# A decoder kernel in three interleaved chains: ScalarE takes both halves of the experts' inner layer, and the orders are made anew

## The chip, the cores and the metric

One NeuronCore of a Trainium2 chip runs the whole program. The metric is the device time of one execution in microseconds (us); a figure for a kernel is the median of several executions. Engines: TensorE (PE in the rows, its weight loads PEld), VectorE (DVE), ScalarE (ACT), GpSimd (POOL), SyncE (SP), which issues the transfers.

## What is computed

Two decoder layers on x of 128 sequences x 64 positions x 128 channels: a Mamba-2 block, a pointer cross attention, a quantised feed-forward net, a self attention with a convolution between its two passes, a second cross attention, and a mixture of eight experts. Only the last one is touched:

```python
def _L1_ffn_ref(x, gate_W, W1, b1, W2, b2):        # 8 experts, top 2, 128 -> 256 -> 128
    logits = x_flat @ gate_W
    gates = jax.nn.softmax(logits, axis=-1)
    tk_g, tk_i = jax.lax.top_k(gates, TOP_K)
    ...
    out = x_flat
    for e in range(E):
        h = jax.nn.relu(x_flat @ W1[e] + b1[e])
        out = out + cw[:, e:e + 1] * (h @ W2[e] + b2[e])
```

Every expert is computed for every token, so nothing depends on the gates but the weights of the sum.

## The kernel before

**Tiles and groups.** The 128 sequences are cut into 16 groups of 8 (512 tokens, T = 4 tiles of 128). The work on a group is cut into three chains, `chain_a` (Mamba, pointer attention, quantised net), `chain_b` (self attention) and `chain_c` (second attention and experts), each with its own PSUM banks PA, PB and PC. While chain A works on group g, B works on g - 1 and C on g - 2.

**Steps and orders.** On each engine a chain is a generator that stops at labels (A28, B14, X5 and so on). A string per engine says whose next piece is issued: in `ORDER["tensor"]` each letter issues the next piece of chain A, B or C on TensorE. The strings are constants. `ORDER["vector"]` and its siblings are used 14 times, once a round; the `fill_` strings lead in, the `drain_` strings lead out, and ahead of them and behind them group 0's chain A (the head) and group 15's chain C (the tail) run alone. So each engine's queue is fixed, and semaphores alone settle when a piece starts. `WARM` gives, piece by piece, how many surplus products of 512 columns TensorE issues ahead of it in the head, the fill, the drain and the tail, whose results nobody reads; there are none in the 14 rounds.

**The experts.** Step E02 takes the gate logits and the inner products of expert 0, and X0 to X7 follow. `up(e)` computes the 256 hidden units of expert e as two halves of 128, three products of 512 columns each (high and low parts of fp16), into PC[:, 0] and PC[:, 1] (L1912 to L1914). ScalarE takes half 0 through bias and ReLU into `hid[:, e % 2, 0]` (L1455), VectorE half 1 into `hid[:, e % 2, 1]` (L1231, an add and a max). The first piece of X{e} on TensorE is `up(e + 1)`, the second the outer product of expert e: 16 products of 128 columns into PC[:, 2] (L1940), which wait for both halves and for VectorE's last sum. VectorE adds the result into `acc` with the token's weight in four instructions (L1244). The inner products of the next expert wait, half by half, until the bank has been read. `hid` has two places, so a half of expert e waits for the outer product of expert e - 2.

**Around them.** The experts run beside the quantised net of chain A: A28 is the layer norm's last step, the rounding to xq and its transposes (L1679, copied by ScalarE to xqT); A29 the first product and, on VectorE, scale and bias into `hb` (L1019), then Gelu on ScalarE; A30 the maxima (L1024, four) and ScalarE's scaling (L1367, four); A31 the rounding (L1030), the transposes (L1695), ScalarE's copies and the second product (L1701); A32 the new residual xB (L1039). A00 and A02 are the next group's statistics, GpSimd's inverse root and the transposes of h (L798, L1546). Chain B has per tile B14 (scores and maxima L1070, shift), B15 (transposed scores, exponentials L1398) and B16 (weighing with the values L1807, reciprocal rc, product cx).

Of the kernel before, what the change touches and what calls it, by code (L numbers as in the profile page):

```python
# [10 lines left out]
ALU = mybir.AluOpType  # L11
ACT = mybir.ActivationFunctionType
# [12 lines left out]
E = 8  # L25
# [16 lines left out]


ORDER = {
    "pool": "BCAAABAABACCAAAA",
    "vector": ("AACBABCBAAABCAABCAABABCACCCABABACCCBBCCCAABCABCBBACBCCBCCBABCCACACCABCBCCAACCABCCABAAAACAC"
               "AAAAAACCBAABABCC"),
    "scalar": ("BAAABACBAABABCAABBCCCBABACCBACBCCBABCCAABAACBCCBBCBBBAABBCABACBCACCABABCCACBBCAAACAABBAAAA"
               "ACCA"),
    "tensor": ("BABABCABABCBBCABCAABBABCCBCABCBABBCCBCABABCBCCABABACBCCBCBCBBCAABBABCCBBABCCBACBCCCBCCBABC"  # L50
               "ACBCBCBCAABAACABCBCCBCAAAAAAAACCAC"),
    "fill_pool": "ABAABAABAAAAAA",
    "fill_vector": "ABBABBBABAABAAAABAABAABABAAABBAABAABBBBBAABABAAABABAAAAAAAAAAABABAAABBBC",
    "fill_scalar": "BABBBBBBAAAAAABAAABBAABABBAAABAABBABABBBBBAABBAAABABABAAAABAAAAABBCA",
    "fill_tensor": ("BABBBBABBABAABBABABABABABBABBBABAABABABBABABBABBBABABBBBBAABBAAABAABBAAAAABAAABBBACC"),
    "drain_pool": "BCBBCC",
    "drain_vector": "CBBCBCBCBCCCCBBCCCBBCCCBBCCCCBCCCBBBCBCCBCCBCBCCCBCBCBCCBCCCBC",
    "drain_scalar": "BBCCBBBCBCBCCCBCBCCBBCCBBCCCBCBCBCBCCBBBCBBBBCCBCBCBBCBCB",
    "drain_tensor": ("BBBCBBCCCBBBCCBCBCBCBCCBBBCBCCBBCBBCCBCCBCBCBCBCCBBCCBBBCBCBCBCBCBCBCBCBCBBBCBCCBBCBCC"),
}  # L60

WARM = {
    "head": "910006000870130000240020000390100000",
    "fill": "000024100002003800000011002003000000002000000000000003080125062000108010000000311000",
    "drain": "00000404200010002250000022000002001000000081000020000000000000000000000000220000100000",
    "tail": "009400401937025036040160611000000000000000",
}


# [33 lines left out]
def program(nc, a, out, groups=GROUPS):  # L103
    ctx = ExitStack()
    with ctx:
# [8 lines left out]
        PC = ctx.enter_context(nc.psum_tensor("PC", [P, 3, 512], fp32))  # L114
# [236 lines left out]
        def sig(name):  # L351

            if name not in s:
                s[name] = sem(name)
            return s[name]
# [299 lines left out]
        def _(v):  # L655
# [451 lines left out]
            def chain_c(i):  # L1107
# [115 lines left out]
                for e in range(E + 1):  # L1223
                    yield f"X{e}"
                    if e == 0:
                        v.wait_ge(sig("xh_ready"), i * T + T)
                    if e < E:
                        v.wait_ge(sig("w1_ps"), i * 16 + 2 * e + 2)
                        if e >= 2:
                            v.wait_ge(sig("w2_ps"), i * 8 + e - 1)  # L1230
                        v.tensor_scalar(hid[:, e % 2, 1, :], PC[:, 1, :], mb1[:, 2 * e + 1:2 * e + 2], 0.0, ALU.add,  # L1231
                                        ALU.max).then_inc(sig("hid_dve"), 1)
                    if e < E:
                        yield f"X{e}"
                    if e == 0:
                        v.wait_ge(sig("b2_ps"), i + 1)
                        v.tensor_tensor(acc[:, :, :], acc[:, :, :], PC[:, 2, :].rearrange("p (t d) -> p t d", t=T),
                                        ALU.add).then_inc(sig("acc"), 1)
                    else:
                        v.wait_ge(sig("w2_ps"), i * 8 + e)  # L1240
                        for t in range(T):
                            if t == 0:
                                v.wait_ge(sig("acc"), i * 8 + e)
                            ins = v.scalar_tensor_tensor(acc[:, t, :], PC[:, 2, t * P:t * P + P], cwt[:, t, e - 1:e],  # L1244
                                                         acc[:, t, :], ALU.mult, ALU.add)
                            if e == E:
                                ins.then_inc(sig("out_ready"), 1)
                        if e < E:
                            ins.then_inc(sig("acc"), 1)
# [15 lines left out]
        def _(act):  # L1265
# [143 lines left out]
            def chain_c(i):  # L1409
# [40 lines left out]
                for e in range(E):  # L1450
                    yield f"X{e}"
                    act.wait_ge(sig("w1_ps"), i * 16 + 2 * e + 1)
                    if e >= 2:
                        act.wait_ge(sig("w2_ps"), i * 8 + e - 1)
                    act.activation(hid[:, e % 2, 0, :], PC[:, 0, :], ACT.Relu, bias=mb1[:, 2 * e:2 * e + 1]).then_inc(sig("hid_act"), 1)  # L1455

            head = chain_a(0)
            until(head, "A11")
# [14 lines left out]
        def _(pe):  # L1473
# [337 lines left out]
            def chain_c(i):  # L1811
# [95 lines left out]
                def up(e):  # L1907
                    for c_ in range(2):
                        if e >= 1:
                            pe.wait_ge(sig(("hid_act", "hid_dve")[c_]), i * 8 + e)  # L1910
                        hi, lo = mw1h[:, e, P * c_:P * c_ + P], mw1l[:, e, P * c_:P * c_ + P]
                        mm(PC[:, c_, :], hi, bhh[:, :], start=True, stop=False)  # L1912
                        mm(PC[:, c_, :], hi, bhl[:, :], start=False, stop=False)
# [15 lines left out]
                for e in range(E):  # L1929
# [2 lines left out]
                        up(e + 1)  # L1932
                    yield f"X{e}"

                    pe.wait_ge(sig("hid_act"), i * 8 + e + 1)
                    pe.wait_ge(sig("hid_dve"), i * 8 + e + 1)
                    pe.wait_ge(sig("acc"), i * 8 + e + 1)
                    for t in range(T):
                        for c_ in range(2):
# [45 lines left out]
```

## Time and profile before

| | |
|---|---|
| median of 3 runs | 2473.92 us (2468.55 to 2475.32) |
| the profiled execution | 2470.88 us |
| its span, first to last instruction | 2469.1 us |
| busy: TensorE, VectorE, ScalarE, GpSimd | 87%, 77%, 46%, 19% of the span |
| one round (stores from 403.65 to 2262.45, 13 rounds) | 143.0 us |
| mean granted TensorE clock | 0.941 of full speed |

The page sums over the whole span, so it does not say which engine holds up which stage. The rounds are read from a table of stretches, cut at the stores; what ends a wait, from the waits of one engine; and who is late in a stretch, from the engines' instructions in order of time. In these a line is: start us, us until the last one has ended, engine, line, operation, output and inputs, count, and in brackets the idle time ahead of it and what ended it. Neighbouring instructions overlap at their ends, so what one of them adds is best read as the distance between two starts.

### The profile page before, as it was taken

The numbers are of one execution on the slowest core, as the hardware profiler recorded it, in microseconds if no ns is written. First come the engines' busy times: TensorE is split into PE (matmuls) and PEld (weight loads), VectorE is DVE, ScalarE is ACT, GpSimd is POOL, SyncE is SP. The second block draws the span as 40 slices with busy tenths as digits, with TensorE's granted clock in tenths as the row PEclk, the third lists the DMA queues.
The fourth block names the chain that finished last, engine by engine and source line by source line (L and its number), as shares of the span: only waits on it lengthen the run. The fifth ranks groups of instructions, "written<-read, shape, count | busy, mean of one in ns | idle before, by whom it ended". The sixth has DMA issues, their size and how long they took to land.

```text
span 2469.1 us, 71668 instructions
## 1 busy us (share of the span) xinstructions
PE 2138.6 (87%) x30636; PEld 1576.1 (64%) x30652; DVE 1900.0 (77%) x6078; ACT 1140.0 (46%) x2019; POOL 457.2 (19%) x948
## 2 busy tenths in 40 slices
PE   4477898898989899898989989898988989898887
PEld 2345676666667666666767666676666667666655
DVE  5456778787887878788788878878787888877654
ACT  2244545445454544545455544545454454544322
POOL 3121212121121212112121211212121121211000
PEclk8799899898999989899999989999998999999999
DMA  4000000000000000000000000000000000000000
GB/s 114 7 5 8 2 15 6 15 6 8 9 6 15 6 15 6 9 8 6 15 6 15 6 10 7 6 15 6 15 6 11 6 7 15 6 4 6 5 6 5
DMA packets 64046, 27.39 MB, mean 11 GB/s; under 512 B 32600, under 2 KB 62624, under 8 KB 63728
## 3 DMA queue, kind: packets, MB, share of 16 engines
q1 hardware_dynamic: 61568, 22.35, 3.6%
q8 instruction: 241, 3.95, 0.7%
q10 hardware_dynamic: 2160, 0.45, 0.1%
q14 instruction: 77, 0.63, 0.1%
HBM read 18.60 MB, written 4.19 MB: 9 GB/s over the span
## 4 chain that ended last, share of the span: by engine, by line
PE 55%; DVE 26%; ACT 10%; issue 5%; POOL 2%; SPq 1%; DMA 0%; DVEq 0%; POOLq 0%
PE PC L1940 6%; PE PB L1807 4%; PE PA L1627 3%; DVE acc L1244 3%; PE PB L1752 3%; PE PA L1632 2%; DVE nmx L1070 2%; PE PA L1613 2%; PE PC L1807 2%; PE PB L1743 2%; PE PB L1774 2%; ACT room_seg L1367 2%; PE PB L1793 2%; PE PC L1912 2%; PE PC L1819 2%
## 5 line engine op out<-in xcount | busy, mean ns | idle before, releaser
L1940 PE MATMUL PC<-mw,room_hidden 128*128 128x128 f32 x2048 | 258.2, 279 | 4.1 <-ACT room_hidden L1455 2.5
L1940 PEld LDWEIGHTS PC<-mw,room_hidden 128*128 128x128 f32 x2048 | 239.6, 192 | 17.3 <-issue 7.7
L554 POOL TENSOR_TENSOR rs<-var,mhalf 128x8 f32<-128x8 f32 (+1 forms) x64 | 75.6, 1182 | 868.5 <-DVE var L794 340.9
L1070 DVE TENSOR_REDUCE nmx<-PB 128x16 f32<-128x1024 f32 x128 | 156.3, 1221 | 71.2 <-PE PB L1752 71.2
L1398 ACT ACTIVATE room_turn<-PB 128x512 f32<-128x512 f32 x256 | 138.6, 594 | 101.3 <-PE PB L1774 100.6
L1807 PEld LDWEIGHTS PB<-Vx,room_turn 128*64 128x64 f32 x4096 | 137.3, 144 | 67.9 <-ACT room_turn L1398 40.5
L1807 PE MATMUL PB<-Vx,room_turn 128*64 128x54 f32 x4096 | 154.2, 231 | 14.9 <-ACT room_turn L1398 14.8
L1244 DVE SCALAR_TENSOR_TENSOR acc<-PC,cwt,acc 128x128 f32<-128x128 f32 x512 | 143.3, 342 | 19.9 <-PE PC L1940 19.9
L1455 ACT ACTIVATE room_hidden<-PC,mb 128x512 f32<-128x512 f32 x128 | 87.6, 684 | 127.3 <-PE PC L1914 127.3
L1276 ACT ACTIVATE room_cturn<-PC 128x512 f32<-128x512 f32 x128 | 69.4, 594 | 128.1 <-PE PC L1880 127.2
L1090 DVE RECIPROCAL rc<-PB 128x16 f32<-128x16 f32 x128 | 32.6, 255 | 112.3 <-PE PB L1807 112.1
L1752 PEld LDWEIGHTS PB<-room_keys 32*64 32x64 f16 x4096 | 66.2, 105 | 73.5 <-issue 54.7
L601 POOL TENSOR_TENSOR prod<-O,sc 128x192 f32<-128x192 f32 x128 | 63.1, 528 | 243.5 <-DVE sc L974 243.5
L1394 ACT ACTIVATE shift<-PB 16x256 bf16<-16x256 bf16 x128 | 47.9, 374 | 127.1 <-PE PB L1758 125.2
L1276 ACT ACTIVATE bhT<-PC 128x512 f32<-128x512 f32 x64 | 38.2, 597 | 147.7 <-PE PC L1825 87.1
L1436 ACT ACTIVATE room_prob<-room_prob 128x512 f32<-128x512 f32 x128 | 77.7, 628 | 57.3 <-DVE room_prob L1152 57.1
L1774 PE MATMUL PB<-room_keys 32*64 32x64 f16 x4096 | 99.1, 203 | 4.5
L554 POOL TENSOR_TENSOR brs<-bvar,mhalf 128x4 f32<-128x4 f32 x32 | 32.2, 1007 | 379.3 <-DVE bvar L1114 379.3
L1743 PE MATMUL PB<-causalb,identb 128*128 128x512 bf16 x256 | 77.2, 383 | 27.6 <-DVE cx L1092 12.6
L1764 PE MATMUL PB<-shift,pick 80*128 80x256 bf16 x512 | 83.8, 289 | 19.9 <-ACT shift L1394 19.8
L1774 PEld LDWEIGHTS PB<-room_keys 32*64 32x64 f16 x4096 | 69.7, 111 | 49.0 <-issue 29.8
L1752 PE MATMUL PB<-room_keys 32*64 32x64 f16 x4096 | 94.7, 197 | 4.6
(373 smaller groups left out, 5530.2 us busy)
## 6 DMA issues: line engine op xcount, KB each, us to landing
xin<-in_x_dram SPq DMA_DIRECT2D x16, 256.0 KB, 3.2
ctxn<-in_ctx_dram SPq DMA_DIRECT2D x16, 256.0 KB, 2.8
out_dram<-acc SPq DMA_DIRECT2D x16, 256.0 KB, 2.3
idsb<-in_itok_BxS_dram SPq DMA_DIRECT2D x32, 64.0 KB, 2.7
maskE<-in_mask_Bx1xSxS_ff_dram SPq DMA_DIRECT2D x16, 128.0 KB, 2.3
room_cturn<-in_L_ffn_W_dram SPq DMA_DIRECT2D x1, 1024.0 KB
room_hidden<-in_L_ffn_W_dram SPq DMA_DIRECT2D x2, 256.0 KB
w_in<-in_L_attn_W_in_dram ACTq DMA_DIRECT2D x1, 274.0 KB, 3.5
```

The costliest lines, as they stand in the source:

```text
L554: pool.tensor_tensor(dst, src, mhalf[:, 0:k], ALU.pow).then_inc(sig(done), 1)
L1070: v.tensor_reduce(nmx[:, t % 2, :], PB[:, :, :].rearrange("p k (a s) -> p (k a) s", s=S), AX.X, ALU.max, negate=True).then_inc(sig("shift_ ...
L1244: ins = v.scalar_tensor_tensor(acc[:, t, :], PC[:, 2, t * P:t * P + P], cwt[:, t, e - 1:e], acc[:, t, :], ALU.mult, ALU.add)
L1276: act.activation(dst, src, ACT.Copy).then_inc(sig(done), 1)
L1398: act.activation(PT[:, t % 2, q, :, :].rearrange("p a s -> p (a s)"), PB[:, q, :], ACT.Exp).then_inc(sig("PT_ready"), 1)
L1455: act.activation(hid[:, e % 2, 0, :], PC[:, 0, :], ACT.Relu, bias=mb1[:, 2 * e:2 * e + 1]).then_inc(sig("hid_act"), 1)
L1743: mm(PB[:, q, :], identb[:, :], causalb[:, :].unsqueeze(1).broadcast_to([P, 8, S]), start=True, stop=False, skip_group_check=True)
L1752: ins = mm(PB[S * b:S * b + S, j % 2, at:at + S], augT[rows_, t, 0, c_, S * b:S * b + S], augT[rows_, t, 1, c_, S * b:S * b + S], start=Fa ...
L1764: mm(PB[:, j % 2, at:at + 256], pick[:, j, :], shift[:, t % 2, :], start=(j < 2), stop=False, skip_group_check=True)
L1774: ins = mm(PB[S * h2:S * h2 + S, j % 2, at:at + S], augT[rows_, t, 1, 2 * cc + h2, S * b:S * b + S], augT[rows_, t, 0, 2 * cc + h2, S * b: ...
L1807: ins = mm(dst[S * b:S * b + S, VW * a_:VW * a_ + 3 * VW], src[:, t % 2, j % 2, 2 * (j // 2) + cc, S * b:S * b + S], vals[:, at:at + 3 * V ...
L1940: ins = mm(PC[:, 2, tile(t)], hid[:, e % 2, c_, tile(t)], mw2[:, 2 * e + c_, :], start=(c_ == 0), stop=(c_ == 1))
```

## The change

VectorE's half of `hid` goes to ScalarE, behind ScalarE's own. Both halves now wait at ScalarE; the two semaphores are renamed `hid_one` and `hid_two`. VectorE's pieces stay as many as before, the first piece of X0 to X7 being empty but for the wait on `xh_ready` in X0.

```diff
@@ chain_c, VectorE @@
                     if e < E:
-                        v.wait_ge(sig("w1_ps"), i * 16 + 2 * e + 2)
-                        if e >= 2:
-                            v.wait_ge(sig("w2_ps"), i * 8 + e - 1)
-                        v.tensor_scalar(hid[:, e % 2, 1, :], PC[:, 1, :], mb1[:, 2 * e + 1:2 * e + 2], 0.0, ALU.add,
-                                        ALU.max).then_inc(sig("hid_dve"), 1)
-                    if e < E:
                         yield f"X{e}"
@@ chain_c, ScalarE @@
-                    act.activation(hid[:, e % 2, 0, :], PC[:, 0, :], ACT.Relu, bias=mb1[:, 2 * e:2 * e + 1]).then_inc(sig("hid_act"), 1)
+                    act.activation(hid[:, e % 2, 0, :], PC[:, 0, :], ACT.Relu, bias=mb1[:, 2 * e:2 * e + 1]).then_inc(sig("hid_one"), 1)
+                    act.wait_ge(sig("w1_ps"), i * 16 + 2 * e + 2)
+                    act.activation(hid[:, e % 2, 1, :], PC[:, 1, :], ACT.Relu,
+                                   bias=mb1[:, 2 * e + 1:2 * e + 2]).then_inc(sig("hid_two"), 1)
@@ chain_c, TensorE @@
-                            pe.wait_ge(sig(("hid_act", "hid_dve")[c_]), i * 8 + e)
+                            pe.wait_ge(sig(("hid_one", "hid_two")[c_]), i * 8 + e)
...
-                    pe.wait_ge(sig("hid_act"), i * 8 + e + 1)
-                    pe.wait_ge(sig("hid_dve"), i * 8 + e + 1)
+                    pe.wait_ge(sig("hid_one"), i * 8 + e + 1)
+                    pe.wait_ge(sig("hid_two"), i * 8 + e + 1)
```

All twelve strings of `ORDER` and the four of `WARM` are replaced. A round's strings keep their length and their count of each letter; the rounds begin at a slightly other piece, so that the fill issues 8 more pieces on VectorE and 3 more on TensorE, and the drain 5 and 2 fewer. Written out as labels, the two orders of a round agree in most places. Those that differ and that the text below speaks of (u is `up`, w the outer product, s the transposes of the shift; .n the tile; X5u is `up(6)`):

```
TensorE before  X4u B16.2 X4w A28 A29.0 B14.3 A29.1 A29.2 X5u A29.3 B15s.3 X5w B15.3 X6u X6w B16.3 A31.. X7w C1 A02 C1
TensorE after   X4u B15.2 X4w X5u A28 B16.2 A29.0 A29.1 A29.2 B14.3 X5w B15s.3 A29.3 B15.3 X6u X6w B16.3 A31.. X7w C1 A02 C1
VectorE before  A28 B16.2 X5h X5a A29.0 B14.3 A29.1 A29.2 A29.3 A30.0 X6h A30.1 X6a A30.2 A30.3 A31.. X7h X7a B16.3 A32
VectorE after   A28 X5h X5a B16.2 X6h A29.0 A29.1 B14.3 X6a A29.2 X7h A29.3 A30.0 A30.1 A30.2 A30.3 A31.. X7a B16.3 A32
ScalarE before  X5 A28 A29.0 A29.1 X6 A29.2 A29.3 B14.3 B15.3 A30 A31.. X7
ScalarE after   X4 B14.2 X5 B15.2 A28 A29.0 X6 B14.3 A29.1 A29.2 A29.3 B15.3 A30 A31.. X7
TensorE before  B12 C2 B13.0 B13.1 C2 A18 A19        after  B12 A18 C2 B13.0 B13.1 C2 A19
TensorE before  A15.1 B15s.3 A15.2 B15.3 A15.3 B25.2 after  A15.1 A15.2 B15s.3 B25.2 B15.3 A15.3   (B15 of the first pass, B05)
```

(X5h on VectorE is the piece that held hid and is now empty; X5a is the sum into `acc` of the expert before, number 4.) The strings of `WARM` hold 242 surplus products before (56 in the head, 71 in the fill, 43 in the drain, 72 in the tail) and 253 after (62, 90, 32, 69).

## Rows read from the trace of the kernel before

**Rows 1.** The page, part 1: busy us (share of span), instructions
```profile
PE 2138.6 (87%) x30636; PEld 1576.1 (64%) x30652; DVE 1900.0 (77%) x6078; ACT 1140.0 (46%) x2019; POOL 457.2 (19%) x948
```

**Rows 2.** Table of stretches: us, then each engine's busy us, granted clock, DMA
```profile
548.00:694.00 146.00, 130.91 (x1899) 98.74 (x1900) 117.44 (x376) 71.23 (x127) 27.86 (x58) 0.93 0.04 9
...
1265.00:1405.00 140.00, 126.14 (x1900) 95.20 (x1900) 116.64 (x375) 70.91 (x127) 28.06 (x58) 0.96 0.04 9
...
2264.00:2375.00 111.00, 99.18 (x1608) 71.34 (x1607) 66.72 (x189) 40.98 (x78) 7.07 (x14) 1.00 0.02 5
...
490.00:523.00 33.00, 32.71 (x487) 24.64 (x486) 28.26 (x104) 10.60 (x21) 6.63 (x13) 1.00 0.01 2
```

**Rows 3.** SyncE in order of time (start us, us): two stores, thirteen apart
```profile
403.65 0.39 SPq L507 DMA_DIRECT2D out_dram<-acc  x1
...
2262.45 0.38 SPq L507 DMA_DIRECT2D out_dram<-acc  x1
```

**Rows 4.** TensorE's waits over twelve rounds, 403 to 2120: us, times, longest
```profile
PE PA L1546 <- DVE h L798: 27.7, 12, 2.3
...
PE PB L1743 <- ACT xqT L1276: 8.4, 12, 0.7
...
PE PC L1940 <- ACT room_hidden L1455: 2.1, 12, 0.2
```

**Rows 5.** Instructions by line and form: count, busy us, mean ns, idle before
```profile
L1231 DVE TENSOR_SCALAR room_hidden<-PC,mb 128x512 f32<-128x512 f32 x128 | 95.3, 745 | 3.1 <-PE PC L1914 2.7 <-issue 0.3
...
L1455 ACT ACTIVATE room_hidden<-PC,mb 128x512 f32<-128x512 f32 x128 | 87.6, 684 | 127.3 <-PE PC L1914 127.3
```

**Rows 6.** VectorE in order of time, experts 5 to 7 of one round
```profile
523.26 0.74 DVE L1231 TENSOR_SCALAR room_hidden<-PC,mb 128x512 f32<-128x512 f32 x1
...
530.38 0.68 DVE L1024 TENSOR_REDUCE amx<-room_seg 128x1 f32<-128x512 f32 x1
530.98 1.12 DVE L1244 SCALAR_TENSOR_TENSOR acc<-PC,cwt,acc 128x128 f32<-128x128 f32 x4
...
536.99 0.74 DVE L1231 TENSOR_SCALAR room_hidden<-PC,mb 128x512 f32<-128x512 f32 x1
...
539.17 1.12 DVE L1039 SCALAR_TENSOR_TENSOR xB<-PA,asc,xb 128x128 f32<-128x128 f32 x4
```

**Rows 7.** TensorE in order of time, the same round
```profile
475.18 1.14 PE L1807 MATMUL PC<-cVx,room_cturn 128*64 128x54 f32 x32 [0.30 <-ACT room_cturn L1276]
...
520.00 1.15 PE L1807 MATMUL PB<-Vx,room_turn 128*64 128x54 f32 x32
...
522.96 0.39 PE L1679 MATMUL PA<-identb,xq 128*128 128x128 bf16 x4
...
538.11 0.84 PE L1701 MATMUL PA<-f2T,room_chan 128*128 128x128 bf16 x8
...
543.93 1.25 PE L1546 MATMUL PA<-ident,h 128*128 128x128 f32 x4 [2.31 <-DVE h L798]
```

**Rows 8.** ScalarE in order of time, the same stretch
```profile
534.05 2.56 ACT L1367 ACTIVATE room_seg<-room_seg,ainv 128x512 f32<-128x512 f32 x4 [1.07 <-DVE ainv L1006]
...
537.67 0.83 ACT L1276 ACTIVATE room_chan<-PA 128x256 f32<-128x256 f32 x2 [0.44 <-PE PA L1695]
538.40 0.68 ACT L1455 ACTIVATE room_hidden<-PC,mb 128x512 f32<-128x512 f32 x1
```

**Rows 9.** Table of stretches: the same steps in two rounds
```profile
443.00:460.00 17.00, 14.89 (x229) 9.70 (x228) 11.77 (x37) 5.35 (x10) 4.22 (x6) 0.80 0.01 2
...
1303.00:1320.00 17.00, 14.85 (x301) 10.72 (x299) 13.15 (x38) 8.05 (x14) 4.22 (x6) 1.00 0.01 2
```

**Rows 10.** TensorE in order of time, in the tail
```profile
2439.86 1.95 PE L1940 MATMUL PC<-mw,room_hidden 128*128 128x128 f32 x16
2441.65 0.38 PE L1912 MATMUL PC<-bhh,mw1h 128*128 128x512 f16 x1
...
2442.73 0.38 PE L1914 MATMUL PC<-bhh,mw1l 128*128 128x512 f16 x1
```

More of the change, by code:

```diff
@@ L44 @@
 ORDER = {
[L45 to L59, printed above, removed]
+    "pool": "CAAABBAAACCAAAAB",
@@ new lines @@
+    "vector": ("AABACAABAACABBCACCACBABACCCBBCCCAABCACBBBACBCCBCCBCABCCAACACCBCCBAACCACCBCAABCACAAAAAAAAAC"
+               "BAABABCACACABBCB"),
+    "scalar": ("CABAAABCABABBACAAABBCCCBABACCBACBCCBABCCAAABACCBCBBCBBBAABBCBAACBCACCAABBCCACBCBAACBAAABAA"
+               "AAAC"),
+    "tensor": ("ABCBABACBBCACBAABBABCCBCABCBABBCCBCABABCBCCAABCBACBCBCBACBBCABBABCCBBABCBCACCBCBCCCBCBACBA"
+               "CCBCCABAAABCBABCCBCAAAAAAAACCACBAB"),
+    "fill_pool": "ABBAAAAABAAAAAB",
+    "fill_vector": "ABBAABBBABBAAAABAAABAAABBAAABBAABAABBBBBAABABAAABABAAAAAAAAAABAABAABABBACACBCBBA",
@@ new lines @@
+    "fill_scalar": "BBABBBABBAAAAABAAABABABABBAAABAABBABABBBABBABABAABABABAAAABAAAAABB",
+    "fill_tensor": ("BABBBBABBBAAABBABABABABABBABBBABAABABAABBBABBABBBABABBBBBAABBAAABAABBAAAABAAAABBBCACBAB"),
+    "drain_pool": "CCBCB",
+    "drain_vector": "BCCBCCCCBBCCCBBCCCBCBCCCBCCCBCBBBCCBCBCCBCCCCBBCCBCBCCCCB",
+    "drain_scalar": "CBBCBBCBCBCBCCCBCBCCBBCCBBCCCBCBCBCBCCBBBBBCBCBCBCBBCBCCBB",
+    "drain_tensor": ("BCBBCBCCBBCCBCBCBCBCCBBBCBCCBBCBBCCCBCBCBCBCBCCBBCCBBBCBCBCBCBCBCBCBCBCBBBCBCCBCCBCB"),
@@ L60 @@
 }
 WARM = {
[L63 to L66, printed above, removed]
+    "head": "912407008270101001150000000090100030",
+    "fill": "010100000012510601000011420255000000001300001000000005590142055000055000000000010000000",
+    "drain": "000005030001000000100031000002021000000003030001000000000100000010000010300000000000",
@@ L67 @@
+    "tail": "009200400928036035004070421000000000000000",
 }
```

## The prediction

> **What bounds the kernel now.** I read the page's busy line first: TensorE is busy for 87% of the span, VectorE 77%, ScalarE 46% [rows 1]. That is an average over stages, so next came the table of stretches. Fourteen of the sixteen groups run in rounds of the same order, one store to the next; thirteen rounds lie between the two stores shown, (2262.45 - 403.65) / 13 = 142.98 us each [rows 3]. In such a round TensorE is busy for 126 to 131 us, VectorE for 117 and ScalarE for 71 [rows 2]. So a round has only about 14 us in which TensorE does nothing, and no change to the other engines can win more than a part of them. The reader is to see two things: the ceiling is low, and it is TensorE's waits, not VectorE's busy share, that the change must shorten.
>
> TensorE's own waits over twelve rounds say which those are. The largest is step A02, the transposes of h, behind VectorE: 27.7 us, or 2.31 us a round. At A29 it waits 0.70 a round for ScalarE's copy xqT, for a ScalarE half of hid 0.18 [rows 4]. Then I read one round in order of time, from the experts' last products to A02, on three engines [rows 6 to 8]. Ahead of that stretch TensorE has no gap: busy 32.7 of the 33 us from 490 to 523 [rows 2].
>
> **What is removed and added.** VectorE loses 8 instructions a group, 128 in all, of 745 ns: 95.3 us of its busy time, 6.0 a round. ScalarE gains the same 128 at the 684 ns that its own half takes, 87.6 us, 5.5 a round [rows 5]. VectorE falls to 111 of 143 us, ScalarE rises to 76.5. The trace's row says that ScalarE does this very tile from PSUM a little faster than VectorE does. The Trainium skill, "ScalarE: Activation LUTs", section "Rules for kernel authors", says to use VectorE and not ScalarE for relu, as VectorE is up to about three times faster per element in bf16; here the tiles are fp32 from PSUM, and the measured row decides against it. The products themselves, the banks and the transfers stay. Relu loads no table beside this group's other functions before (no table load stands at that line), so none is expected for the second half.
>
> **What lies on the path.** Only three of the eight removed instructions stand in VectorE's unbroken run from the last experts to A02 (at 523.26, at 536.99 and one between), each 0.65 us from its start to the next instruction's: 2.0 us a round if all else followed [rows 6]. It doesn't, since the new orders place other work between. I followed the new orders with the durations of these rows, relative to TensorE's start at A28, 522.96 [rows 7].
>
> TensorE now does the six inner products of expert 6 ahead of A28 and the weighing B16 of tile 2 behind it. Six products are 1.30 us (five steps from 2441.65 to 2442.73 are 0.216 each [rows 10]); the weighing shows 1.15, of which some 1.1 counts [rows 7]. A28 thus starts at about 523.2. B16 covers ScalarE's copy, so the 0.70 wait goes. Transposes and B16 end at 524.5, three products of A29 at 525.2, the scores B14 at 526.4, the products of expert 5 at 528.3. VectorE takes the maxima of B14 from 526.5 to 528.1, but its sum for that expert (1.12 by its row, 1.03 from its start to the next) needs TensorE's 528.3: it ends at 529.4. Two hb of A29 at 0.66 give 530.7, four reductions A30 at 0.60 each (530.38 to 530.98) give 533.1, and the small steps 0.75: 533.85. Before, ScalarE began the same scaling at 534.05 [rows 6, 8]. So of 2 us taken from VectorE's queue **0.2** arrives here; the rest becomes waits of VectorE for TensorE.
>
> Behind that, TensorE is less late: expert 6's inner products are done already, and it reaches the transposes A31 some 1.5 us sooner. Before, ScalarE's last pair of copies waited 0.44 us for them [rows 8]. ScalarE's four scalings (2.6 us) and four copies then run closed up and the last f2 product ends at 538.3, not 538.95 [rows 7]. VectorE, without its hid, has the sum X7 done at 538.0 and rc and cx at 538.5: step A32 starts at **538.5 instead of 539.17** [rows 6]. The statistics, GpSimd's root and A02 follow at unchanged length: 0.67 us a round.
>
> What the second half costs: at expert 7 ScalarE has both halves behind its copies, two times 0.68 from 537.9 on, to 539.2. TensorE's last expert product waits for it until 539.2, and is done at 541.1 as before; behind it are 0.5 of transposes, then A02 at 543.3. It is hidden by A02's wait, of which 1.6 us are left; without that cover it would cost 0.7 us a round. At experts 0 to 6 TensorE has at least 1.7 us of other work between the inner products and the outer ones of the same expert, so 2 x 0.684, half of it beside the second inner product, stays covered. Behind the new wait for the second inner product stand, on ScalarE, the shift copy B14 (experts 1, 4 and 6) and the exponentials B15 (expert 5); TensorE needs each only behind work of 1 us or more. I take 0 for them; were the cover missing at all four, 4 x 0.69 = 2.8 us a round.
>
> Of the remaining reordering, A18 now fills the gap ahead of B13, and A15 and B25 change places: TensorE's waits there are 0.24, 0.27 and 0.30 us a round, of which one is shown [rows 7]; I take half, **0.4**, with 0 and 0.8 as ends. B03 and B02 are moved too, but the chain through A04 and the last Silu that A06 waits for keeps its length by my count: 0. The calls to GpSimd move by one place only, between waits of many us; the sync queue keeps its order, and it waits for steps that move by less than 1 us. 0.
>
> **The sum.** 0.67 + 0.4 = 1.1 us a round, times 14 rounds: 15 us. In the fill, VectorE and TensorE have the same work in other orders, and in the drain VectorE is busy 67 of 111 us only [rows 2], so the hid there was hidden. Surplus products go from 242 to 253: 11 x 0.22 = 2.4 us at most, in places where TensorE waits. In the tail an expert takes 3.3 us of TensorE alone (2.0 outer, 1.3 inner [rows 10]), and both halves fit beside the 2.0. I take 0 for all three, with +-6, half of the drain's 12 us of TensorE gaps. The profiled execution took 2470.88 us (span 2469.1); minus 15 is 2456. The median of the runs is 3.0 us above that execution: **2459**.
>
> **The unknown size: the clock.** Rounds of the same work differ by 6 us: 140 at a mean clock of 0.96, 146 at 0.93 [rows 2]. The same steps of a round go at 0.80 (2.4 GHz but half of it, 1.2, for some 7 us) in one round and at 1.00 in another [rows 9]; the fall comes behind stretches in which TensorE had waited. The new order shifts these waits, so a round may win or lose up to 3 us, 42 us in all; I take 0 and keep half, 21, in the range both ways, and the whole as cases of their own.
>
> **The rivals.**
> (a) *VectorE's relief arrives in full.* For it: the chain of waits runs along VectorE in this stretch, and A02's 2.31 is the largest wait. Against: my count has TensorE itself late at A28. Then 2.0 instead of 0.2, 0.67 - 0.2 and 0.4 more, 2.9 us, and a slow-clock spell less in some rounds (up to 0.5 a round on average): 3.3 x 14 = 46, so 2428.
> (b) *Nothing comes of it.* TensorE's busy time bounds the round and each wait turns up at the next step; that the change does not do what it says. For it: TensorE's 87%, and that VectorE already waits for TensorE ahead of A28. 2470 to 2478.
> (c) *Slower by the clock.* If the gaps at A02 and before A12 fall so that the half clock comes in the longer form in every round, each is like the slowest, 146 us: 3 x 14 = 42, minus 15: 2501. It decides as soon as the mean clock of a round falls under 0.935.
> (d) *Slower by ScalarE's queue.* The second half waits for its inner product at the head of ScalarE's queue, with the shift copies behind it. At three uncovered places a round 3 x 0.69 = 2.1, times 14, 29 us, minus 15: 2488. It decides when TensorE's waits for shift and hidden grow by over 1.1 us a round. A ScalarE slower at relu, as the page quoted above has it, would add to this case alone.
>
> **How the numbers follow.** Small gain as summed, 0.40, with a range of its own from 2446 to 2472; (a) 0.22; (b) 0.18; (c) 0.12; (d) 0.08. A measurement of this kernel can tell about 0.3% (7.4 us) from no change. Faster by more (under 2466.5): three quarters of the forecast's 0.40, and (a), and a little of (b), 0.55; slower (over 2481.3): (c), (d), 0.20; the rest, 0.25, within. The range takes in (a) and (d), and the clock's half either way: 2426 to 2490.
>
> **What would show each step right or wrong.** VectorE's busy time falls by about 95 us and ScalarE's rises by about 88, with the second half at 0.68 us. The wait of A29 for xqT is gone. A02's wait falls from 2.3 to some 1.6 us, and the outer product's wait for ScalarE's hidden rises from 0.18 to under 1 us. VectorE's idle time grows by about as much as it lost in work. The mean round is 141.9 us. I am wrong if the chain of waits still runs unbroken along VectorE from A28 to A32, if A02 is reached over 1.5 us earlier, or if rounds of 146 us become the rule.

## The result and the profile after

The changed kernel takes **2440.0 us**, the one before 2474.5 in the same runs: a ratio of 0.9865, with a 95% interval from 0.9849 to 0.9881. The forecast was 2459. The sign and the range were right, the size was not: 34 us came where 15 were summed.

The page of the changed kernel, part 1 (as in [rows 1]), and the granted clock in its 40 slices:

```profile
PE 2109.7 (87%) x30633; PEld 1556.2 (64%) x30663; DVE 1808.7 (74%) x5950; ACT 1218.2 (50%) x2147; POOL 457.0 (19%) x948
...
PEclk8789899999999999999999999999999999999999
```

The same line on the page of the kernel before:

```profile
PEclk8799899898999989899999989999998999999999
```

VectorE lost 91 us of work and ScalarE gained 78. TensorE, whose recorded instructions are as many as before (30633 for 30636), is busy for 29 us less. Nothing in the diff makes a product of the reference smaller, so the same work went faster. That is the first sign of the clock: 9 of its 40 slices stood under 9 before, and now 4 do, all ahead of the rounds.

SyncE in order of time, changed kernel (start us, us), the two stores that answer to [rows 3]:

```profile
409.38 0.39 SPq L507 DMA_DIRECT2D out_dram<-acc  x1
...
2226.28 0.38 SPq L507 DMA_DIRECT2D out_dram<-acc  x1
```

A round is (2226.28 - 409.38) / 13 = **139.76 us**, where it was 142.98. Thirteen rounds give 41.9 us. The lead before the first store grew by 5.7 us and what follows the second by 4.8; the span fell by 31.4.

Table of stretches, changed kernel, columns as in [rows 2]: three rounds from store to store.

```profile
688.89:830.06 141.17, 126.86 (x1899) 94.63 (x1900) 111.10 (x367) 75.71 (x135) 28.13 (x58) 0.96 0.04 9
830.06:968.97 138.91, 125.24 (x1899) 93.96 (x1900) 111.11 (x367) 75.71 (x135) 28.13 (x58) 0.98 0.04 10
...
1388.13:1528.45 140.32, 126.38 (x1898) 95.72 (x1900) 111.27 (x367) 75.83 (x134) 27.80 (x58) 0.96 0.04 9
```

The same order runs in each, and their length follows the clock in the column behind POOL. Before, a round took 140.1 to 146.0 us at 0.96 to 0.93; now it takes 137.9 to 141.2 at 0.98 to 0.96.

TensorE's waits over twelve rounds, changed kernel, 409 to 2088 us (us, times, longest), beside [rows 4]:

```profile
PE PA L1543 <- DVE h L798: 19.6, 12, 1.6
...
PE PC L1937 <- ACT room_hidden L1449: 9.6, 12, 0.8
...
PE PA L1676 <- DVE xq L1015: 3.6, 12, 0.3
```

A02 waits 1.64 us a round for 2.31, the last expert product 0.80 for 0.18, and A29's wait for xqT is gone. The first two **together are as long as before**: 2.44 us for 2.49. The idle time ahead of A02 was not removed, it was cut in two, with some 2.5 us of products between the parts (541.79 to 544.25 in the lines below). The stretch from A28 to A02 in order of time, changed kernel, TensorE:

```profile
525.09 0.40 PE L1676 MATMUL PA<-identb,xq 128*128 128x128 bf16 x4 [0.29 <-DVE xq L1015]
...
536.14 1.14 PE L1804 MATMUL PB<-Vx,room_turn 128*64 128x54 f32 x32 [0.52 <-ACT room_turn L1392]
...
540.15 0.84 PE L1698 MATMUL PA<-f2T,room_chan 128*128 128x128 bf16 x8
541.79 2.02 PE L1937 MATMUL PC<-mw,room_hidden 128*128 128x128 f32 x16 [0.80 <-ACT room_hidden L1449]
...
545.89 1.25 PE L1543 MATMUL PA<-ident,h 128*128 128x128 f32 x4 [1.64 <-DVE h L798]
```

and ScalarE:

```profile
533.71 1.28 ACT L1392 ACT_TABLE_LOAD   x1
535.00 1.08 ACT L1392 ACTIVATE room_turn<-PB 128x512 f32<-128x512 f32 x2
536.17 2.56 ACT L1361 ACTIVATE room_seg<-room_seg,ainv 128x512 f32<-128x512 f32 x4
...
539.71 0.83 ACT L1270 ACTIVATE room_chan<-PA 128x256 f32<-128x256 f32 x2 [0.45 <-PE PA L1692]
```

and VectorE, the maxima of B14, the sum of expert 5 and step A32:

```profile
528.60 1.23 DVE L1070 TENSOR_REDUCE nmx<-PB 128x16 f32<-128x1024 f32 x1
...
530.58 1.13 DVE L1238 SCALAR_TENSOR_TENSOR acc<-PC,cwt,acc 128x128 f32<-128x128 f32 x4 [0.33 <-PE PC L1937]
...
541.13 1.13 DVE L1039 SCALAR_TENSOR_TENSOR xB<-PA,asc,xb 128x128 f32<-128x128 f32 x4 [0.41 <-PE PA L1698]
```

From A28 to A02 it takes 545.89 - 525.09 = 20.80 us; before it took 543.93 - 522.96 = 20.97 [rows 7]. The stretch gave 0.17 us. The prediction had A28 itself 0.24 late (523.2 for 522.96) and A02 0.67 early all the same, so it counted on 0.9 from A28 on. Some 3.0 of the 3.2 us a round came from elsewhere.

### The profile page after: what moved, and what is told of

Same layout as the page of the kernel before. It is cut to its first block, busy times and chain, and to the rows that moved or that the text cites. A ratio compares the mean times of both kernels' runs of the same rounds, so it can differ in the third digit from the quotient of the medians.

```text
span 2437.7 us, 71580 instructions
## 1 busy us (share of the span) xinstructions
PE 2109.7 (87%) x30633; PEld 1556.2 (64%) x30663; DVE 1808.7 (74%) x5950; ACT 1218.2 (50%) x2147; POOL 457.0 (19%) x948
## 4 chain that ended last, share of the span: by engine, by line
PE 55%; DVE 24%; ACT 10%; issue 7%; POOL 2%; SPq 1%; DMA 0%; another core or an unknown queue 0%; DVEq 0%; POOLq 0%
PE PC L1937 6%; PE PB L1804 5%; PE PB L1749 3%; PE PA L1624 3%; PE PA L1629 2%; PE PA L1610 2%; DVE nmx L1070 2%; PE PB L1740 2%; PE PC L1804 2%; PE PB L1771 2%; PE PC L1909 2%; POOL rs L554 2%; ACT room_seg L1361 2%; PE PB L1790 2%; DVE st L761 2%
## 5 line engine op out<-in xcount | busy, mean ns | idle before, releaser
L1804 PEld LDWEIGHTS PB<-Vx,room_turn 128*64 128x64 f32 x4096 | 131.5, 139 | 63.8 <-ACT room_turn L1392 49.6
L1804 PE MATMUL PB<-Vx,room_turn 128*64 128x54 f32 x4096 | 147.6, 226 | 22.8 <-ACT room_turn L1392 22.7
L1392 ACT ACTIVATE room_turn<-PB 128x512 f32<-128x512 f32 x256 | 138.9, 596 | 44.0 <-PE PB L1771 42.1
L1909 PE MATMUL PC<-bhh,mw1h 128*128 128x512 f16 x256 | 98.4, 384 | 0.0
L1910 PE MATMUL PC<-bhl,mw1h 128*128 128x512 f16 x256 | 97.8, 382 | 0.0
```

The costliest lines, as they stand in the source:

```text
L1392: act.activation(PT[:, t % 2, q, :, :].rearrange("p a s -> p (a s)"), PB[:, q, :], ACT.Exp).then_inc(sig("PT_ready"), 1)
L1804: ins = mm(dst[S * b:S * b + S, VW * a_:VW * a_ + 3 * VW], src[:, t % 2, j % 2, 2 * (j // 2) + cc, S * b:S * b + S], vals[:, at:at + 3 * V ...
```

## Where the time is: TensorE's half clock

To see where, I cut the thirteen rounds into stretches of 1 us and read the granted clock of each. The clock stands at full speed, 2.4 GHz, or for a few us at half of it, 1.2; (1 - granted) x 2 us of each stretch, summed, is the time at 1.2. Before it is **198.6 us** in the thirteen rounds, after the change **112.6**. It comes in spells at few places, most of them behind waits of TensorE (the last of the thirteen rounds has no A02: chain A is through by then):

```
place of the spell                      before            after
A02, 3.4 us, behind the longest wait    12 of 12          6 of 12
at the second scores of chain C and
  behind them, 6.8 us                   13 of 13          13 of 13
17 us later, at A14                     8 of 13, 6.8 us   1 of 13, 3.4 us
ahead of the second scores, 3.4 us      4 of 13           0
```

Of the 86 us that fell away, 20 stood at A02, 14 ahead of the second scores and 51 about A14.

Table of stretches, kernel before: TensorE's wait at A02, the 3.5 us behind it, what follows, and the 8 us around the gates, behind the second scores:

```profile
541.50:544.00 2.50, 0.18 (x3) 0.07 (x1) 2.02 (x14) 0.60 (x1) 2.15 (x2) 1.00 0.00 0
544.00:547.50 3.50, 3.50 (x16) 3.22 (x17) 3.19 (x12) 0.60 (x1) 0.47 (x1) 0.53 0.00 0
547.50:561.00 13.50, 13.29 (x128) 9.25 (x126) 12.36 (x37) 9.91 (x17) 6.80 (x23) 0.99 0.08 22
...
582.00:590.00 8.00, 6.54 (x41) 6.26 (x40) 6.45 (x12) 4.75 (x8) 1.02 (x1) 0.59 0.00 0
```

TensorE in order of time, kernel before, at the head of that last stretch: the second scores and A12 with their waits:

```profile
579.97 0.78 PE L1869 MATMUL PC<-room_hidden 32*64 32x64 f16 x32 [1.63 <-DVE room_prob L1143]
...
583.52 3.96 PE L1613 MATMUL PA<-ones,room_gate 128*128 128x128 f32 x16 [1.46 <-ACT room_gate L1330]
```

The table again, for the changed kernel: the 3.5 us behind A02's wait in a round with the spell and in the next without:

```profile
545.89:549.40 3.51, 3.51 (x16) 3.16 (x17) 3.51 (x15) 0.60 (x1) 0.54 (x1) 0.61 0.00 0
686.09:689.60 3.51, 3.51 (x25) 3.00 (x26) 3.51 (x15) 1.20 (x2) 0.54 (x1) 1.00 0.00 0
```

With the spell TensorE gets through 16 instructions, without it through 25. The Trainium skill, "TensorE: Matmul & The Clock Gate", section "What's actually happening", names the same two levels, 1.2 and 2.4 GHz, and sets the level by how busy TensorE has been. The rows agree in the two levels, and in that most falls stand behind waits (A02: behind 2.31 us in 12 of 12 rounds).

Three theories can be told apart. **Clock**: the gain is the spells that fell away, and takes neither VectorE's relief nor the new orders as such. **Orders**: the new orders are shorter work at any clock. **Relief**: VectorE's 6 us a round arrive.

## The experiments

In the expectations, half-clock time is the sum described above. The products that `keep` adds write to a bank whose content nobody reads any more at that point. Half-clock times, rounds and spells are those of the profiled execution of each run; the medians are over four or more executions.

**1. The move alone**: the changed code with the orders and surplus products of before.

```diff
@@ ORDER and WARM of the changed kernel @@
-    "pool": "CAAABBAAACCAAAAB",
+    "pool": "BCAAABAABACCAAAA",
...
```

> Only the move of hid to ScalarE, with the orders and surplus products of before. Theory 'clock' (the 31 us between the two traces are TensorE's half-clock time, 198 us of it in 13 rounds before, 112 after; the stretch A28 to A02 itself is worth 0.2 us a round): the move alone changes how long TensorE waits, so the half-clock time in the rounds may take any value between the two, and the time must follow it, 0.5 us per us of half clock, from 2474; the median then lies within 3 us of 2474 minus half of the half-clock time saved. Theory 'relief' (VectorE's shorter queue arrives at A02): A02 is reached 1.3 to 2 us a round earlier whatever the clock, 2474 - 18 to 28 = 2446 to 2456, and the wait of A02 for h falls from 2.3 to under 1 us. Theory 'orders' (the new orders alone bring the gain): 2470 to 2478.

Measured: 2451.4 us, ratio 0.9915 [0.9885, 0.9946]. Half-clock time 112.6 us in thirteen rounds: as little as the whole change has. Table of stretches, this kernel, two rounds from store to store:

```profile
408.78:548.64 139.86, 125.03 (x1900) 94.22 (x1900) 111.82 (x367) 75.59 (x135) 28.33 (x58) 0.98 0.04 10
...
1248.28:1391.32 143.04, 127.91 (x1900) 95.70 (x1900) 111.92 (x367) 75.58 (x135) 28.26 (x58) 0.95 0.04 9
```

Ten of its rounds have one spell of 6.8 us; nine of them take 139.9, the last 138.3. Two with a second such spell take 143.05. By these rounds a half-clock us costs 3.15 / 6.8 = 0.46 us. TensorE's waits show 1.64 at A02 and 0.80 at the last expert product, as in the changed kernel, and A28 to A02 takes 21.3 us, 0.3 *longer* than before. So moving the instructions alone saved nothing on that stretch, but split the wait, and A02's spell was gone in eleven of twelve rounds; those about A14 went from 8 to 3.

No theory got all of this right. The median lies in the range of relief (2446 to 2456), but A02 is not reached earlier and its wait is 1.64, not under 1. The clock theory, at 0.5 us per us of half clock, wanted 2431 and missed by 20 us. Its thirteen rounds did get 30.9 us shorter (140.60 each), but the lead grew by 5.1, and the profiled execution, 2445.3, is the fastest of the four; the others took 2451.2 to 2452.5.

**2. The orders alone**: the kernel before with the new orders and surplus products.

```diff
@@ ORDER and WARM of the kernel before @@
-    "pool": "BCAAABAABACCAAAA",
+    "pool": "CAAABBAAACCAAAAB",
...
```

> Only the new orders and surplus products, hid's second half still on VectorE. Theory 'orders': 2440 to 2448, with a half-clock time in the rounds near the 112 us of the changed kernel. Theory 'relief': the eight instructions are back in VectorE's queue, 2 us a round of them in the run from A28 to A32, so 2465 or more. Theory 'clock': the time follows the half-clock time of its rounds by 0.5 us per us, plus what the longer VectorE run adds to A28 to A02, which I expect at 0.5 to 1.5 us a round.

Measured: 2548.4 us, ratio 1.0312 [1.0279, 1.0345]. TensorE's waits, this kernel, 409 to 2240 us:

```profile
PE PB L1807 <- ACT room_turn L1398: 40.0, 25, 2.8
PE PC L1912 <- DVE room_hidden L1231: 31.5, 36, 1.3
```

With hid still on VectorE these orders leave TensorE waiting for hid itself, ahead of the next inner product (31.5 us here; the kernel before has no such wait among its 16 largest), and A19 to A28 takes 46.1 us for 41.0, A28 to A02 24.5 for 21.0. The half clock is not what makes it slow: 185 us in thirteen rounds, less than before. The theory of the orders (2440 to 2448) is refuted; that of relief (2465 or more) holds; the clock theory had 0.5 to 1.5 us for A28 to A02, where 3.5 came. Each against the kernel before in the same runs, the move alone gives -21 us, the orders alone +76, both -34: the orders are good only with the move.

**3. The surplus products of before** under the changed code and orders.

```diff
@@ WARM of the changed kernel @@
-    "head": "912407008270101001150000000090100030",
+    "head": "910006000870130000240020000390100000",
...
-    "tail": "009200400928036035004070421000000000000000",
+    "tail": "009400401937025036040160611000000000000000",
```

> The changed kernel with the surplus products of before (242, not 253, at the old counts per piece). They stand in the head, fill, drain and tail only. Theory 'clock' and 'orders' both expect the rounds as in the changed kernel, 139.8 us a round, and the rest within +-6 us: 2434 to 2446. If the rounds change by over 0.5 us each though no instruction in them differs, what decides the rounds' clock is the point in time at which they begin.

Measured: 2449.9 us, ratio 0.9909 [0.9879, 0.9940], above the 2434 to 2446 expected, though the rounds are as expected (139.90). So the new counts are worth some 10 us: 6.4 of it behind the last of the fourteen stores, 1.5 ahead of the first, 2 in the rounds between.

Set beside run 1 (2451.4), this shows what the new orders do without new counts: next to nothing for the whole kernel. They save 9 us in the thirteen rounds (139.90 for 140.60 each) and lose 11 behind the fourteenth store (217.9 us for 206.9) and 2 ahead of the first.

**4 to 6. TensorE's waits filled in the kernel before**, without any part of the change. The products are placed where TensorE waits anyway: run 4 at A02 and ahead of the second scores, run 5 at A02 alone, run 6 at A02, at A12 and ahead of the scores.

```diff
@@ TensorE, ahead of chain A @@
+            def keep(g, n):
+                for _ in range(n if 2 <= g < groups else 0):
+                    mm(PA[:, 2, :], identb[:, :], identb[:, :].unsqueeze(1).broadcast_to([P, 4, P]), start=True, stop=True)
@@ chain A, behind A02's place in the order (all three) @@
+                keep(i, 8)
@@ chain A, behind A12's place (run 6) @@
+                keep(i, 3)
@@ chain C, ahead of scores(1) (runs 4 and 6) @@
+                        if t == 1:
+                            keep(i + 2, 6)
```

> The kernel before with surplus products in its rounds at the two places where TensorE waits longest: 8 of 512 columns (8 x 0.216 = 1.7 us) ahead of A02's wait of 2.3 us, 6 (1.3 us) ahead of the second scores of chain C, where it waits 1.6 us. They fit into the waits, so they take no time by themselves while the clock is full. Theory 'clock': the half-clock time in 13 rounds falls from 198 us to under 60 and the time with it, by 0.5 us per us: 2474 - 70 = 2404, and in any case under 2440. Theories 'relief' and 'orders': the waits stay as they are, nothing is gained, 2474 or a few us more.

> The kernel before with surplus products ahead of A02's wait alone (8, 1.7 us of 2.3). Theory 'clock': the 3.4 us of half clock at A02 vanish in all rounds, as they did with the move alone, and the stretch A02 to A12 goes from 38.42 us on average to 36.45, the value it has in the kernels without that fall; the rounds then last 141.0 plus what the other two falls do, and the median is 2444 to 2456. Theory 'relief': A02 to A12 shortened because VectorE reached its later steps earlier; with VectorE's work unchanged the stretch stays over 37.5 and the median over 2468.

> The kernel before with surplus products at three places: 8 ahead of A02, 6 ahead of the second scores, 3 ahead of A12. With two places the half-clock time of 13 rounds was 102 us. Theory 'clock': the third fills the wait of 1.5 us behind which the 6.8 us of half clock stand; if they go, rounds of 138 us (the sum of the stretches' shortest times with two places filled was 137.8) and a median near 2405; if the fall comes anyway, 141 to 142 us a round and 2445 to 2455, which would mean that these waits are not what makes that clock fall.

```
                     median us   ratio [95%]               round    half clock, 13 rounds
4  A02 and scores    2445.3      0.9888 [0.9857, 0.9918]   140.98   102 us
5  A02 alone         2445.4      0.9882 [0.9860, 0.9904]   140.76   123
6  all three         2432.0      0.9827 [0.9805, 0.9849]   140.17    75
```

TensorE in order of time and the table of stretches, run 5, at A02:

```profile
543.89 1.89 PE L1543 MATMUL PA<-identb 128*128 128x512 bf16 x8
546.37 1.10 PE L1551 MATMUL PA<-ident,h 128*128 128x128 f32 x4 [0.59 <-DVE h L798]
```

```profile
546.37:549.87 3.50, 3.50 (x25) 3.00 (x26) 3.50 (x13) 1.20 (x2) 0.54 (x1) 1.00 0.01 2
```

Eight products that compute nothing wanted, in a wait that stood there anyway, keep the clock up: the transposes of h take 1.10 us and not 1.25, and 25 instructions pass where 16 did. From A02 to A12 every round takes 36.5 us, where it took 38.4 on average, and the kernel is 29 us faster, most of the 34 that the change gives; both numbers are as the clock theory expected. Its VectorE still does hid (116.7 us busy a round) and its orders are the old ones. Run 4 missed what the clock theory expected (half-clock time under 60 us, a median under 2440): filling the scores' wait without A12's did not lift the second spell, and with 20 us less of half clock than run 5 it is no faster. Run 6, with all three, lifts part of that spell; its 2432 lies between the two cases that were expected (2405, or 2445 to 2455). Run 5 touched A02 alone, and yet the spells about A14 fell from eight of 6.8 us to three, with four of 3.4, and those ahead of the scores went: what stands at A02 bears on falls some 25 and 50 us later. Of the 76 us of half clock that it took away, 41 are A02's own, some 20 lie about A14 and 14 ahead of the scores; in what way is open.

**7. The control**: the same eight products in the kernel before at A24, in a dense stretch.

```diff
@@ chain A, behind the wait for Pm of A24 @@
                     pe.wait_ge(sig("Pm_step"), i * 4 + 4)
+                    keep(i, 8)
```

> The control for the filled runs: the kernel before with the same 8 surplus products a round, not ahead of A02's wait but ahead of A24, in a stretch in which TensorE has no gap. Theory 'clock' (it is the filling of waits that keeps the clock up): the half-clock time of 13 rounds stays near 199 us within +-35 and the products add up to 8 x 0.216 = 1.7 us a round, 24 us: 2485 to 2500. Were the gain due to the products as such (more work on TensorE anywhere), the half-clock time would fall to near 120 and the median to 2445 to 2465.

Measured: 2489.6 us, ratio 1.0081 [1.0042, 1.0119], with ten executions from 2478 to 2513; half-clock time 194 us, nearly as before (199); A19 to A28 is 1.4 us longer. All as expected: it is the place that helps, not the products.

**8. VectorE's freed time taken back** in the changed kernel: one addition of 682 ns on a tile nobody reads, wherever hid stood.

```diff
@@ chain C, VectorE @@
                     if e < E:
+                        if e or not first(i):
+                            v.wait_ge(sig("spared"), i * 8 + e)
+                        v.tensor_tensor(spare[:, :], fb1[:, :], fb1[:, :], ALU.add).then_inc(sig("spared"), 1)
+                    if e < E:
                         yield f"X{e}"
```

> The changed kernel, with VectorE adding a constant tile to itself into a spare tile (128x512, about 0.68 us) at each place where its half of hid stood: its queue is as long as before, but nothing waits for that result. Theory 'relief': the gain is VectorE's time, so at least half of it is lost: 2456 or more. Theory 'clock' and 'position' (in the run with the new orders and hid on VectorE it was TensorE waiting for hid itself that cost 4.5 us a round): 20.7 us of waits of VectorE for TensorE and more stand at these places and hide it; the rounds lose 0 to 1 us, 2440 to 2452, and more only where the half-clock time rises.

Measured: 2462.0 us, ratio 0.9949 [0.9932, 0.9967] to before: 22 us of the 34 are gone, at the same half-clock time (111 us). A round is 1.8 us longer, 1.4 from A19 to A28 and 0.6 from A28 to A31. That is where the theory of relief put it (2456 or more) and outside what the clock theory allowed (2440 to 2452). VectorE's relief is therefore not idle: the new orders use it. By itself it wins nothing, since the move under the old orders (run 1) has a round of 139.9 us at one 6.8 us spell, where the old code has 139.3 to 139.6 (run 5).

**9 to 11. The same fills under the change**, to weigh the orders with the clock taken out: run 9 is the move with old orders and 5, 3 and 6 products at A02, A12 and the scores; run 10 the changed kernel with the same; run 11 the changed kernel with 5, 6 and 6.

```diff
@@ runs 9 and 10 (run 11 with keep(i, 6) at A12) @@
+                keep(i, 5)
...
+                keep(i, 3)
...
+                            keep(i + 2, 6)
```

> The move of hid alone, with the orders of before, and the surplus products of the filled runs in its rounds (5 ahead of A02, 6 ahead of the second scores, 3 ahead of A12). Compared with the changed kernel filled in the same way (138.1 us a round, 2414) it tells what the new orders are worth with the clock taken out. Theory 'clock' (the new orders are worth under 1 us a round by themselves): 138 to 139.3 a round, 2415 to 2432, with 27 to 60 us of half clock in 13 rounds. Theory 'orders' (they are worth the 0.8 us a round and the 11 us that lie between the move alone and the whole change, or more): 139.3 or more, 2435 or more at a like half-clock time.

> The changed kernel with surplus products in its rounds: 5 ahead of A02's wait (1.64 us left), 6 ahead of the second scores of chain C (1.63), 3 ahead of A12 (1.3), each 0.216 us at full clock. Theory 'clock': the half-clock time of 13 rounds falls from 112 us, mostly 6.8 us a round between the second scores and A14; if all of it goes, 139.8 - 4.3 + about 0.5 for products that do not fit = 136 us a round, 2390; if only the 3.4 us at A02 go, 139.2 a round and 2432. Theory 'relief' or 'structure': no gain, 2440 to 2450.

> The changed kernel with 5, 6 and 6 surplus products ahead of A02, the second scores and A12 (3 more at A12, where 0.77 us of wait were left). Theory 'clock': the last 34 us of half clock in 13 rounds, which stand behind A12, go in part; 137.3 to 138.3 a round and 2405 to 2418. If the products delay A12 instead, 138.5 and more, 2420.

```
                            median us   ratio [95%]               round    half clock, 13 rounds
 9  move, filled            2438.8      0.9880 [0.9850, 0.9910]   140.55   78 us
10  changed, filled         2414.3      0.9796 [0.9732, 0.9859]   138.10   27
11  changed, filled more    2407.0      0.9737 [0.9715, 0.9759]   137.38    7
```

Table of stretches, run 11, one round (ten of the thirteen are 137.3 to 137.4), and TensorE in order of time at the scores:

```profile
544.40:681.75 137.35, 126.71 (x1916) 93.37 (x1917) 111.03 (x367) 75.76 (x135) 28.16 (x58) 1.00 0.04 10
```

```profile
572.57 1.46 PE L1540 MATMUL PA<-identb 128*128 128x512 bf16 x6
574.37 0.78 PE L1873 MATMUL PC<-room_hidden 32*64 32x64 f16 x32 [0.34 <-DVE room_prob L1143]
```

The clock is 1.00, and the rounds, which differed by 6 us before, are alike to 0.1 in ten of thirteen; two take 138.4 and have one spell of 3.4 us, and the last, in which chain A is through, takes 135.8. This kernel beats both: 65 us under before, 33 under the change. Run 11 came out as expected. Run 10 lies between its two expected values (2390 and 2432); one of its four executions took 2443.1 us at a mean clock of 0.954, the others 2414.1 to 2414.5 at 0.972 or more: 29 us more at a lower clock, in one and the same program. Run 9 missed what the clock theory expected (2415 to 2432): under the old orders the falls about A12 and A14 aren't lifted by the same products, and so the new orders also bear on the clock.

Now the change can be priced apart from the clock. Rounds whose only spell is the 6.8 us one behind the scores take 139.3 to 139.6 in run 5 (old code, A02 filled), 139.9 in run 1 (move alone) and 138.9 in the changed kernel. Taking each part of the round at its shortest, by TensorE's starts of the steps over twelve rounds, in the filled runs of the old code (5 and 6) and of the changed one (10 and 11):

```
us                        old code   changed
A02 to A12                36.46      36.31
A12 to A14                11.99      11.20
A14 to A16                12.36      13.03
A16 to A19                15.23      14.35
A19 to A28                41.03      41.64
A28 to A02                20.98      20.80
difference of the sums               -0.7
```

The sums are 138.0 and 137.3 us. No run has a round of the old code at a full clock, so its sum is an estimate from parts; with run 4, whose A14 to A16 was once 12.14, the difference is 0.5. Done in the same way for the move under the old orders (runs 1 and 9) the sum is 138.3: the move alone makes a round 0.3 longer, and the new orders behind it make it 1.0 shorter.

At a full clock the change is worth **0.4 to 0.7 us a round**, 5 to 9 us of the 41.9 in thirteen rounds. The other 33 to 37 are clock. That is an estimate by what is left over; it fits the 86 us of half clock that fell away, which at 0.46 us each are 40, and at the 0.30 of run 11 (138.4 - 137.35 for 3.4 us) are 26. It also fits run 1, with the same 86 us: its rounds gave 30.9 us net of what the move alone costs, an estimated 13 x 0.3 = 4, so some 35 by the clock.

## Why the prediction was wrong in size

By its own steps:

- *VectorE -95, ScalarE +88, the second half at 0.68 us.* Measured -91, +78 and 0.687. The hidden halves themselves are now 175.5 us for 87.6, which is the +88; busy time rose by less because it counts the overlapping ends of neighbouring instructions once (the durations of all ScalarE instructions, added up, grew by 88.5). VectorE's idle time grew by 60 us, not by the 91 of busy time lost, as the span became shorter. Lines of the changed kernel by form, as in [rows 5]:

```profile
L1451 ACT ACTIVATE room_hidden<-PC,mb 128x512 f32<-128x512 f32 x128 | 88.0, 687 | 0.6 <-PE PC L1911 0.6
L1449 ACT ACTIVATE room_hidden<-PC,mb 128x512 f32<-128x512 f32 x128 | 87.5, 684 | 97.9 <-PE PC L1911 97.1
```

  The second halves had waited 0.6 us in all: rival (d), a blocked ScalarE queue, is out; TensorE's waits for shift and hidden grew by 0.8 us a round together, under the 1.1 that were to be its sign. For this tile, fp32 from PSUM, the measured 687 ns against VectorE's 745 also go against the rule of the Trainium skill, "ScalarE: Activation LUTs", section "Rules for kernel authors", which gives its reason for bf16.
- *No xqT wait, A02's wait 1.6, the outer product's under 1.* The numbers came: gone, 1.64, 0.80. For A02's wait that was luck in part. It was to shrink because A02 came 0.67 earlier behind unchanged products; counted from A19, A02 came 0.4 us later, and the products ahead of its wait ended 1.1 later.
- *ainv 0.2 us earlier, A32 0.67 us earlier.* Missed. From A28, ainv is done after 11.05 us for 11.06, and the stretch gave 0.17, where 0.9 were counted. From A19, the stretch did not get shorter at all: A28 comes 0.61 later and A02 0.4. A28 was not held up by TensorE alone, as I had it, but waits 0.29 for VectorE's xq. Behind it the maxima of B14 and the sum of the expert start 0.2 and 0.4 us later than I counted (528.60 and 530.58, that is 3.5 and 5.5 behind A28, for 3.3 and 5.1). Two things more were left out: ScalarE is free for the scalings only at 536.08, behind a table load and two exponentials, so an earlier ainv would have found it busy; and its last copies still wait 0.45 for TensorE, a wait that I had let vanish. VectorE's step A32 now waits 0.41 for these products.
- *A18 and A15/B25: 0.4 of 0.8.* A16 to A19 gave 0.88, beyond the upper end, and A12 to A14 0.79, but A14 to A16 took back 0.67 and A19 to A28 0.61 (0.24 of it forecast). I had looked at places where the new order fills a gap, not at those where it opens one. Both terms together: 1.1 forecast, 0.4 to 0.7 measured.
- *The clock: taken as 0, with 21 us either way.* **This is the step that failed.** The mechanism stood in the text (a fall behind waits, rounds of 140 and 146 us, "the new order shifts these waits"); the term was mis-sized: it was 33 to 37 us, more than the whole forecast. The rows to size it were there. A02's spell stood in all twelve rounds that have the step, right behind the longest wait, and my own sum shortened that wait from 2.3 to 1.6 and put another of up to 1 us ahead of the last product. That would have given the term a sign and an upper size: two rounds of before, 146.0 and 141.1 us, differ by 10.2 us of half clock in whole spells, 0.48 each, and 12 spells of 3.4 us are 20 us, if all go; six went. The larger part, 51 of the 86 us, stands about A14, some 50 us behind A02. [Rows 9] show that spell: the stretch that goes at 0.80 in one round and at 1.00 in another is the one about A14. But no row ties it to A02, and run 5, which lifts some 20 us there by filling A02, explains less than half of the 51.
- *Fill, drain and surplus: 0 +- 6.* Missed: the lead grew by 5.7 us and the end by 4.8, 10.5 together, although run 3 puts the new surplus counts at -10. So this term hid part of the miss in the rounds: 41.9 us there, 31.4 in the whole span. Half-clock time in the lead went from 81 to 99 us and behind the last store from 14 to 27; at 0.46 these are 8 and 6 us, so the clock would explain them, but no run tests it.
- *Rivals.* (a) had the right order of size (46) for the wrong reason: A28 to A02 hardly moved. Its relief is real under the new orders (run 8) and is used up by them. (b) and (c) did not come.

Open: why the A02 spell falls in six rounds of twelve in the changed kernel and not in the others, with the same instructions and the same 1.64 us wait; what lifts the spells about A14; and the parts of the reordering one by one.

## What to carry to other kernels

Where TensorE is at 87% and rounds of the same code differ in length, list the spells of half clock with the wait ahead of each before summing durations: a change that only splits the longest wait may bring more than the work it moves (run 1: 30.9 us less in thirteen rounds, though the move alone costs an estimated 0.3 in each). Some surplus products in a wait that stands anyway are the cheap test, and here the larger gain (29 us for eight products in one place, 65 with fills at three places and the change); in a dense place they cost. An order written for one assignment of work to engines is not good for another: compare the change only as a whole.

## What was unexpected of the hardware

A wait of 2.31 us cost a 3.4 us spell at 1.2 GHz in every round; 0.8 and 1.64 us, with 2.5 us of products between them, cost it in 6 rounds of 12, and in one of 12 under the old orders. A wait also reached further than its own spell: filling A02's alone left three spells of 6.8 us and four of 3.4 about 50 us later, where eight of 6.8 had been. In the rounds the spells came in two lengths almost throughout, 3.4 and 6.8 us. And with them gone, ten of thirteen rounds are 137.3 to 137.4 us long.
